# One score pass for long and group attention with softmax weights turned on TensorE, state values by DMA, and another merge of two batch streams

## The edit

Long and group attention now run the same one-pass sequence as self and cross attention: the scores of the stacked parts are computed once, with the sign turned, DVE writes them masked to pq with the row extreme, ACT exponentiates, PE transposes, ACT copies, PE multiplies. The second scores, the turned maxima with their DMAs, the rows of ones and zeros and ACT's mask writes are gone. In the state stage the mixes are made in the order v, w, r, k, g, each followed by its projection; the values go to DRAM and return broadcast over the rows by DMA; the sums are 32 rows wide in four column groups, which leaves the output in another order of features (the weights g and o are reordered on the host); the root of the group norm goes from ACT and a DVE reciprocal to a power on GpSimd. TURNS is new throughout.

```diff
 ATT = (
     ("sa", 16, 16, 16, S, "mul"),
     ("ca", 16, 16, 16, S, "mul"),
-    ("la", 16, 16, 16, 2 * S, "key"),
-    ("ga", 32, 8, 8, S, "add"),
+    ("la", 16, 16, 16, 2 * S, "sub"),
+    ("ga", 32, 8, 8, S, "sub"),
 )
 STREAMS = 2
 TILES = [h * 2 * k // 512 for _, h, _, _, k, _ in ATT]
-FOLD = (2, 3)
-FOLD_AT = NB * ATT[2][3]
-ZEROS = (FOLD_AT - NB * ATT[3][3]) * ATT[3][2] * ATT[3][4]
-ONES = 2 * max(ATT[a][2] * S for a in FOLD)
+STACKED = (2, 3)
...
         seq += [f"A{a}.{i}"] if i < n else []
         seq += [f"E{a}.{i - 1}"] if 0 <= i - 1 < n else []
         seq += [f"B{a}.{i - 3}"] if 0 <= i - 3 < n else []
-        seq += [f"P{a}.{(i - 8) // 4}", f"O{a}.{(i - 8) // 4}"] if i >= 8 and i % 4 == 0 else []
+        if i >= 8 and i % 4 == 0:
+            r, runs = (i - 8) // 4, ATT[a][4] // S
+            seq += [f"P{a}.{r}"]
+            if r % runs == runs - 1:
+                seq += [f"O{a}.{r // runs}"]
...
-def twice(a):
-
-    n, runs, seq = TILES[a], ATT[a][4] // P // 2, [f"A{a}.{i}" for i in range(TILES[a])] + [f"m{a}", f"M{a}", f"F{a}"]
-    for i in range(n):
-        if ATT[a][5] == "add":
-            seq += [f"G{a}.{j}" for j in range(0 if i == 0 else i + 1, min(i + 2, n))]
-        seq += [f"B{a}.{i}"]
-        if i % 4 == 1 and i >= 4:
-            seq += [f"P{a}.{i // 4 - 1}"]
-        if i % 4 == 3 and i // 4 % runs == 0 and i // 4 >= runs:
-            seq += [f"O{a}.{i // 4 // runs - 1}"]
-    return seq + [f"P{a}.{n // 4 - 1}", f"O{a}.{n // 4 // runs - 1}"]
...
-SHIFT = ["n4", "N4", "n5", "N5"] + [f"r{i}" for i in range(2)] + [f"f{i}" for i in range(5)] + ["r3", "r4"] \
-    + ["r4.r", "r4.k", "r4.v", "r4.g", "r5"] + ["r6", "R6", "r7", "R7", "r8", "r9", "R9", "r10", "r11", "n6", "N6"] \
+SHIFT = ["n4", "N4", "n5", "N5"] \
+    + ["r0", "r1", "f2", "r4.v", "f1", "r3", "r4", "f3", "r4.r", "f0", "r4.k", "f4", "r4.g", "r5"] + ["r6", "R6", "r7", "R7", "r8", "r9", "R9", "r10", "r11", "n6", "N6"] \
     + ["r12", "r13", "r14", "r15"]
-ATTEND = [once(0), once(1), twice(2), twice(3)]
+ATTEND = [once(a) for a in range(4)]
...
 TURNS = (
...
-    5, 1, 8, 1, 12, 1, 4, 1, 11, 1, 14, 1, 3, 1, 3, 2, 5, 1, 2, 4, 1, 4, 1, 1, 1, 5, 1, 2, 1, 7, 1, 13, 1, 1, 1, 1,
...
+    4, 1, 1, 1, 2, 1, 2, 1, 29, 1, 6, 1, 9, 1, 4, 1, 2, 1, 4, 1, 4, 3, 2, 5, 2, 8, 1, 14, 1, 7, 2, 1, 1, 7, 1, 1, 1,
...
 def tile_heads(a, i):
 
-    ht = 512 // ATT[a][4]
-    if ATT[a][5] == "mul":
+    if ATT[a][4] == S:
         return i // 2 % 2, i // 4 * 4 + i % 2 * 2
-    return divmod(i * ht, ATT[a][1])
+    return i // 4 % 2, i // 8 * 4 + i % 4
...
+MIXED = (2, 1, 3, 0, 4)
...
+                yield "r4.v"
+                sp.wait_ge(lin_act.sem, LIN_OUT[b, "v"])
+                sp.dma_start(z.scr_v.rearrange("(c p) t -> p c t", p=P), z.vT).then_inc(z.v_out.sem, 16)
+                sp.wait_ge(z.v_out.sem, z.v_out.at(it, 1))
+                for i in range(2):
+                    sp.dma_start(z.kv_a[i].rearrange("p j t -> p (j t)"),
+                                 z.scr_v.rearrange("(h o j) t -> h o (j t)", o=1, j=8)[16 * i:16 * i + 16]
+                                 .broadcast_to([16, 8, 8 * S])).then_inc(z.va_in.sem, 16)
+                for q in range(4):
+                    sp.dma_start(c2(z.vP)[32 * q:32 * q + 32], z.scr_v.rearrange("(g a c) t -> c g a t", a=2, c=4)[q]
+                                 ).then_inc(z.vp_in.sem, 16)
...
+                yield "R9"
+                pool.wait_ge(z.gv_ok.sem, z.gv_ok.at(it, 1))
+                pool.tensor_tensor(z.gr[:, :], z.gs[:, :], mhalf[:, :], ALU.pow).then_inc(z.gr_ok.sem, 1)
...
-                        k = ks[j if name == "la" else 0][0:FOLD_AT, (h0 if name == "la" else h0 + j) // per, :]
-                        mm = pe.matmul(t[:, j * S:j * S + S], qs[0:FOLD_AT, h0 if name == "la" else h0 + j,
+                        k = ks[j if name == "la" else 0][0:NB * hd, (h0 if name == "la" else h0 + j) // per, :]
+                        mm = pe.matmul(t[:, j * S:j * S + S], qs[0:NB * hd, h0 if name == "la" else h0 + j,
                                                                  qc * P:qc * P + P], k, start=True, stop=True)
                     mm.then_inc(sA_full.sem, 1)
 
...
-                def raw(i):
-
-                    g, s, c, pr = tiles[i]
-                    n = B_AT[z.b(it), a, i]
-                    t = psB[n % T_RING]
-                    if mode == "add":
-                        pe.wait_ge(z.sB_pre.sem, z.sB_pre.at(it, i + 1))
-                    elif n >= T_RING:
-                        pe.wait_ge(p_full.sem, n - T_RING + 1)
-                    if i == 0:
-                        pe.wait_ge(lin_dve.sem, LIN_OUT[z.b(it), name + "_m"])
-                        pe.wait_ge(z.fold_in.sem, z.fold_in.at(it, 2 * (FOLD.index(a) + 1)))
-                    for j in range(2):
-                        hh = 4 * g + 2 * pr + j
-                        mm = pe.matmul(t[:, j * S:j * S + S],
-                                       ks[c // 2][0:FOLD_AT + 2, hh // per, c % 2 * P:c % 2 * P + P],
-                                       qs[0:FOLD_AT + 2, hh, :], start=(j == 0 and mode != "add"), stop=True,
-                                       skip_group_check=True)
-                    mm.then_inc(sB_full.sem, 1)
-
                 def product(r):
 
-                    g, s = divmod(r, nch // 2)
+                    g, qc = divmod(r, keys // S)
                     n = R_AT[z.b(it), a, r]
                     pe.wait_ge(p_full.sem, B_AT[z.b(it), a, 4 * r + 3] + 1)
                     o = O_AT[z.b(it), a, g]
-                    if s == 0 and o >= 1:
+                    if qc == 0 and o >= 1:
                         pe.wait_ge(o_out.sem, o)
-                    for c in range(2):
+                    for c in range(nch):
                         for j in range(4):
-                            hh = 4 * g + j
-                            if mode == "mul":
-                                src = pt_query(n, c, j)
+                            if keys == S:
+                                src, to = pt_query(n, c, j), psO[32 * j:32 * j + 32, 0:S]
                             else:
-                                src = pt_tile(n, 2 * c + j // 2)[:, (j % 2) * S:(j % 2) * S + S]
-                            mm = pe.matmul(psO[32 * j:32 * j + 32, 0:S], z.value_columns(a, 2 * s + c, hh // per), src,
-                                           start=(s == 0 and c == 0), stop=(2 * s + c == nch - 1),
-                                           skip_group_check=True)
+                                src, to = pt_tile(n, j)[:, c * P:c * P + P], psO[32 * j:32 * j + 32, qc * P:qc * P + P]
+                            mm = pe.matmul(to, z.value_columns(a, c, (4 * g + j) // per), src,
+                                           start=(c == 0), stop=(c == nch - 1), skip_group_check=True)
                     mm.then_inc(pv_run.sem, 1)
...
-                for f in range(5):
-                    yield f"f{f}"
-                    t = lin(it, z, f"f{f}", "mx" if f == 0 else None)
+                def mixed(f):
+                    t = lin(it, z, f"f{f}", "mx" if f == MIXED[0] else None)
                     for i in range(2):
                         mm = pe.matmul(t[:, i * S:i * S + S], W["maa2"][:, 0, f * H + i * P:f * H + i * P + P],
                                        z.xxx[:, f // 4, :], start=True, stop=True)
                     mm.then_inc(lin_full.sem, 1)
 
-                yield "r3"
-                pe.wait_ge(z.xm_ok.sem, z.xm_ok.at(it, 2))
-                t = lin(it, z, "t1")
-                feat(t[:, 0:S], W["td1"], 0, z.xm[:, 1]).then_inc(lin_full.sem, 1)
-                yield "r4"
-                t = lin(it, z, "t2", "t1")
-                for i in range(2):
-                    mm = pe.matmul(t[:, i * S:i * S + S], W["td2"][:, 0, i * P:i * P + P], z.td,
-                                   start=True, stop=True)
-                mm.then_inc(lin_full.sem, 1)
-                for n, f in (("r", 3), ("k", 0), ("v", 2), ("g", 4)):
-                    yield f"r4.{n}"
-                    if n == "r":
-                        weights(it, 2, 1)
-                        pe.wait_ge(z.xm_ok.sem, z.xm_ok.at(it, 5))
-                    feats(it, z, n, W[n], 0, z.xm[:, f])
+                for k, (f, n) in enumerate(((2, "v"), (1, None), (3, "r"), (0, "k"), (4, "g"))):
+                    yield f"f{f}"
+                    mixed(f)
+                    if n:
+                        yield f"r4.{n}"
+                        if n == "v":
+                            weights(it, 2, 1)
+                        pe.wait_ge(z.xm_ok.sem, z.xm_ok.at(it, k + 1))
+                        feats(it, z, n, W[n], 0, z.xm[:, f])
+                        continue
+                    yield "r3"
+                    pe.wait_ge(z.xm_ok.sem, z.xm_ok.at(it, k + 1))
+                    t = lin(it, z, "t1")
+                    feat(t[:, 0:S], W["td1"], 0, z.xm[:, 1]).then_inc(lin_full.sem, 1)
```

(226 more changed lines are left out.)

99 lines of the change are left out of this document (27 added, 72 removed), and 38 rows, old and new, of tables (LIN_STEPS, TURNS).

## The computation

```python
x, ctx, masks = inputs                                     # x, ctx (4, 256, 256); a layer's output is the next one's x
...
def attention(q, k, v, mask):                              # layer 0: self, then cross attention, 16 heads of 16
    scores = jnp.einsum('bhqd,bhkd->bhqk', q, k) / jnp.sqrt(jnp.float32(HD))
    scores = scores * mask - 10000.0 * (1.0 - mask)
    probs = jax.nn.softmax(scores, axis=-1)
    return jnp.einsum('bhqk,bhkd->bhqd', probs, v)
...
# layer 1 ("long"): 16 heads of 16, keys = context and x (512), mask on the context keys, then an MLP
# layer 2 ("group"):
NH = 32
KVH = 8
scores = jnp.einsum('bkgld,bksd->bkgls', q, k) * scale
scores = scores + encoder_attention_mask[:, :, None, :, :]
attn = jax.nn.softmax(scores, axis=-1)
out = jnp.einsum('bkgls,bksd->bkgld', attn, v)
...
# layer 3 ("state"), 32 heads of 8:
xm = xa[:, :, None] + sx[:, :, None] * (maa_stack + xxx)
xk, xw, xv, xr, xg = (xm[:, :, j] for j in range(5))
w = jnp.exp(-jnp.exp(time_decay + jnp.tanh(xw @ td_w1) @ td_w2)).reshape(b, l, h, s_)
r = (xr @ Wr.T).reshape(b, l, h, s_)
k = (xk @ Wk.T).reshape(b, l, h, s_)
v = (xv @ Wv.T).reshape(b, l, h, s_)
g = jax.nn.silu(xg @ Wg.T)
def step(s, rkvw):
    r_t, k_t, v_t, w_t = rkvw
    a = k_t[..., :, None] * v_t[..., None, :]
    out = jnp.einsum('bhi,bhij->bhj', r_t, u * a + s)
    s = a + w_t[..., :, None] * s
    return (s, out)
...
og = ((og - m) / jnp.sqrt(va + 1e-05)).reshape(b, l, e) * gn_w + gn_b
x1 = x + og * g @ Wo.T
```

## The kernel as it stood

| | |
|---|---|
| median of 3 executions | 1222.39 us (1220.68 to 1234.35) |
| profiled execution | 1216.93 us, its span 1215.1 us |
| PE busy | 936.1 us (77%) |
| DVE busy | 701.9 us (58%) |
| ACT busy | 577.7 us (48%) |
| chain that ended last | PE 52%, DVE 26%, ACT 11%, DMA 5%, issue 4% |
| granted TensorE clock, mean | 0.883 |
| ACT exponential on pq, one pass, 256 columns | 256 of them, 115.7 us busy |
| ACT exponential from psB, second pass, 512 columns | 192 without bias, 592 ns mean; 64 with bias, 684 ns mean |
| ACT copy psB to pt, one pass, 512 columns | 128 of them, 75.0 us busy |

### Its profile

How to read it: one execution, slowest core, us unless ns; L and a number is a source line. 1 busy time by engine, 2 the same in 40 slices (tenths; PEclk the granted TensorE clock), 3 DMA queues, 4 the chain that set the end, 5 groups by cost and what they waited for, 6 DMA issues and landing times.

```text
span 1215.1 us, 15937 instructions
## 1 busy us (share of the span) xinstructions
PE 936.1 (77%) x5728; PEld 637.7 (52%) x5728; DVE 701.9 (58%) x2192; ACT 577.7 (48%) x1165; POOL 88.6 (7%) x112
## 2 busy tenths in 40 slices
PE   3989897877786869576788988877878757686765
PEld 2656575545454436464556666654464533354554
DVE  2779746555163744766676863646533447447575
ACT  1768654134533876231465764620626229771203
POOL 4000101100011000000020001011000100000000
PEclk9799989879988879888798998887788878997988
DMA  8001405321123000001040110315011210000000
GB/s 276 1 1 44 117 1 130 125 42 32 40 66 107 5 2 1 1 1 35 1 140 1 44 37 12 83 70 144 1 32 40 66 40 2 2 1 0 1 1 17
DMA packets 32765, 53.42 MB, mean 44 GB/s; under 512 B 4856, under 2 KB 25464, under 8 KB 31200
## 3 DMA queue, kind: packets, MB, share of 16 engines
q1 hardware_dynamic: 26176, 28.65, 9.8%
q0 software_dynamic: 5936, 21.63, 5.3%
q10 hardware_dynamic: 576, 2.13, 0.4%
HBM read 44.26 MB, written 7.95 MB: 43 GB/s over the span
## 4 chain that ended last, share of the span: by engine, by line
PE 52%; DVE 26%; ACT 11%; DMA 5%; issue 4%; POOL 1%; SPq 1%; POOLq 0%; DVEq 0%; ACTq 0%
PE psL L690 13%; PE psL L697 6%; PE psO L820 5%; PE psL L869 5%; PE psA L768 4%; DVE psA L1379 4%; ACT pt L1116 3%; PE psB L781 3%; DVE stk L1543 3%; PE psB L799 3%; PE psA L753 3%; PE psL L718 2%; DVE psA L1361 2%; PE psL L984 2%; DMA stk<-scr_q 2%
## 5 line engine op out<-in xcount | busy, mean ns | idle before, releaser
L1379 DVE CUSTOM_DVE_ANT_0 psA<-psA,pm 128x256 f32<-128x256 f32 (+1 forms) x384 | 185.8, 544 | 107.0 <-PE psA L753 106.3
L799 PE MATMUL psB<-stk 98*128 98x256 bf16 x512 | 104.4, 302 | 55.0 <-ACT psB L1099 28.7
L1088 ACT ACTIVATE pq<-pq,rmax 128x256 f32<-128x256 f32 x256 | 115.7, 502 | 43.6 <-DVE rmax L1369 42.7
L690 PE MATMUL psL<-actT,place 128*128 128x256 f32 x448 | 121.5, 429 | 14.1 <-DMA place<-in_W_w_co 5.5
L1116 ACT ACTIVATE pt<-psB 128x512 f32<-128x512 f32 x192 | 110.4, 592 | 45.6 <-PE psB L799 45.0
L753 PE MATMUL psA<-stk 96*128 96x256 bf16 x512 | 101.0, 307 | 37.3 <-DVE rmax L1379 27.1
L820 PE MATMUL psO<-pt,pm 128*32 128x256 f32 x1536 | 113.6, 417 | 10.9 <-ACT oh L1126 4.4
L690 PEld LDWEIGHTS psL<-actT,place 128*128 128x128 f32 x448 | 95.2, 219 | 35.5 <-issue 11.1
L799 PEld LDWEIGHTS psB<-stk 98*128 98x128 bf16 x512 | 41.2, 104 | 113.0 <-ACT psB L1099 56.1
L768 PE MATMUL psA<-stk 16*128 16x256 f32 (+1 forms) x512 | 83.2, 447 | 11.5 <-DVE rmax L1369 11.3
L781 PE MATMUL psB<-ident,pq 128*128 128x128 f32 x512 | 86.2, 302 | 5.4 <-ACT pt L1113 5.3
(11 more groups left out here) (167 smaller groups left out, 1490.9 us busy)
## 6 DMA issues: line engine op xcount, KB each, us to landing
place<-in_W_w POOLq DMA_DIRECT2D x4, 1024.0 KB, 6.7
place<-in_W_m POOLq DMA_DIRECT2D x4, 1024.0 KB, 6.5
scr_q<-stk SPq DMA_DIRECT2D x8, 384.0 KB, 2.7
stk<-scr_q SPq DMA_DIRECT2D x8, 384.0 KB
stk<-scr_q SPq DMA_DIRECT2D x8, 256.0 KB
place<-in_W_w_qkv POOLq DMA_DIRECT2D x2, 768.0 KB, 6.5
scr_kc<-stk SPq DMA_DIRECT2D x4, 384.0 KB, 2.7
stk<-scr_kc SPq DMA_DIRECT2D x4, 384.0 KB
```

The source lines that it names most:

```text
L690: mm = pe.matmul(t, w[:, kc, col:col + m], rhs[:, kc, :], start=(kc == 0), stop=(kc == n - 1))
L799: mm = pe.matmul(t[:, j * S:j * S + S], ks[c // 2][0:FOLD_AT + 2, hh // per, c % 2 * P:c % 2 * P + P], qs[0:FOLD_AT + 2, hh, :], start=(j ...
L1088: ins = act.activation(p[:, j * S:j * S + S], p[:, j * S:j * S + S], ACT.Exp, bias=z.rmax[:, col:col + 1], scale=-1.0)
L1379: ins = dve.tensor_tensor_reduce(t, t, madd, 1.0, NEG, ALU.add, ALU.max, z.rmax[:, qc * 32 + h0 + j:qc * 32 + h0 + j + 1])
```

## Forecast, written ahead of the run

PE was taken to carry most of the path in long and group attention, and two streams trading DVE and PE steps in the state stage: 1222 + 17 (attention) - 40 (state stage) - 15 (merge) = about 1184 us, range 1130 to 1238.

## Timing with the edit

Run time went down by 4.8%.

The kernel took 1165.41 us (median of 4, 1162.9 to 1168.75) against 1223.36 us of the kernel before (median of 4, run beside it): ratio 0.952, interval 0.948 to 0.956, so 58 us faster.

A forecast was written before the change was run, and what follows sets the result against it.

The forecast's parts named there:

- attention with its merge: Long and group attention in one pass plus the new merge of the streams: 17 us slower, less 15 us credited.
- the state stage: State stage: selecting matmuls go, sums in column groups, values by DMA, root off ACT; 40 us faster on the path.
- the merge as a separate 15 us: New interleaving of the two streams: 15 us faster, as one-pass attention leaves no stretch with only scores to give.
- the attention by itself: Long and group attention: more PE work against 58 us of idle before scores returned; 17 us slower in sum.
- the work of PE, priced without its clock: Attention on PE: about 172 us of transposes for 104.4 us of second scores, some 7 us more for products.
- the state stage without its root: State stage: selecting matmuls (35.6 us) go, sums drop from 31.8 to about 10 us; part of the 40 us.
- the root: Group norm's root in the state stage: leaves ACT with its table loads, counted within the 40 us.
- The strongest way to the other side: Group attention: ACT and PE block each other, none of 58 us returns; state stage waits on its DMA: 1245 us.

## Afterwards

### Why the prediction was right in sum and wrong in parts

The forecast was 1184 us (1130 to 1238), 38 us faster; measured were 58 us. The sign held, and the parts did not: attention with its merge was put at 2 us slower and gave 64 us; the state stage was put at 40 us faster and stands 5 us slower on its face (a ratio of 0.952 with it, 0.947 with that of before, their intervals overlapping), 39 us faster but for one instruction.

**Main cause.** One-pass long and group attention together with the merge made for it. With both, and the state stage of before, the kernel took 1156 us against 1219 us. Neither did it alone: the two passes under the new stagger took 1314 us, the one pass under the old stagger 1243 us. The trace says where it came from. PE's busy time rose from 936.1 to 959.7 us, and its idle time fell from 279.0 to 197.2 us. The new state stage on top changed the time by little (a ratio of 0.952 for 0.947): its 39 us of gain were eaten by the root of the group norm on GpSimd, which cost 44 us.

**Step that failed: the merge as a separate 15 us.** The forecast made the attention by itself 17 us slower (75 us more work for PE, 58 us of its waits returned) and credited the merge with 15 us. The attention by itself came out near that: one pass under the old stagger, carried over with the attention loops kept apart, was 22 us slower than the kernel before, with 62.6 us more busy time of PE, 42.6 us less idle time, and 54 us less idle before scores and transposes (97.7 to 43.9 us) where 58 us were forecast. The merge was worth not 15 but 87 us: the same instructions under the new one took a ratio of 0.947 for 1.018, with 39.0 us less busy and 39.2 us less idle. Yet it is no gain of its own, for it made the two passes 95 us slower; the waits before their second scores grew from 55.0 to 92.2 us. The likely reason is argued from the code: a one-pass loop fills the ring of four tiles in SBUF, so two such loops can hardly interleave, and the new merge lays projections, MLPs or a state stage of the other stream beside a loop. Both staggers were carried over from the other kernel, not tuned for it, so what a merge tuned anew for either attention would reach stays open.

**Step that was mis-sized: the work of PE, priced without its clock.** The forecast counted 75 us more (172 us of transposes and 7 us for products of half the columns, less 104 us of second scores); with both parts it was 23.6 us. The transposes added 161.6 us. The products didn't grow: 70.6 + 36.3 us against 113.6 us. Most of the rest is the clock. Its two levels are 1.2 and 2.4 GHz, a granted 0.5 and 1.0, and a stretch between is a mix. In the kernel before, projection matmuls of L690 took 634 ns (median of four, from 158 to 160 us) at the lower level and 379 ns (median of 36, from 160 to 180 us) at the upper. PE was busy at the lower level for 219.5 us before, for 205.2 us with one pass under the old stagger, and for 142.9 us with one pass under the new one. As an estimate, 40% (634 to 379 ns) to half of the busy time at the lower level is what the clock costs. Then the clock gave back 31 to 38 us from the kernel before to that with both parts, and 25 to 31 of the 39.0 us between the two staggers.

How waits bring the clock down shows in the kernel before, in the stretch at 0.69. PE waited there 3.7 us for DVE's masking in the first pass, and 3.9 us for the maxima's DMA behind it:

```profile
237.00:240.00 3.00, 0.70 (x3) 0.23 (x4) 2.93 (x8) 0.00 (x0) 0.00 (x0) 0.74 0.75 234
240.00:243.00 3.00, 2.84 (x10) 0.56 (x10) 3.00 (x11) 0.00 (x0) 0.00 (x0) 0.50 0.74 201
...
252.00:255.00 3.00, 0.14 (x2) 0.16 (x3) 0.22 (x1) 0.00 (x0) 0.00 (x0) 1.00 0.03 6
255.00:258.00 3.00, 1.78 (x12) 1.03 (x11) 1.41 (x4) 2.55 (x3) 0.00 (x0) 0.58 0.00 0
258.00:261.00 3.00, 3.00 (x15) 1.89 (x14) 1.83 (x5) 2.31 (x4) 0.00 (x0) 0.50 0.01 3
...
267.00:270.00 3.00, 2.47 (x31) 1.18 (x24) 1.42 (x4) 2.14 (x6) 0.00 (x0) 1.00 0.00 0
```

Behind each gap the clock is at 0.50 while PE is busy again (2.84 and 3.00 us of 3), and in the last row it is back at 1.00. In one pass, from 270 to 300 us, PE was busy 29.65 us of 30 at 1.00. The Trainium skill, "TensorE: Matmul & The Clock Gate", Part 1, says that the slow level is the default and sustained activity lifts it; these rows agree. Busy time in a window alone doesn't tell the clock: the changed kernel has 0.72 from 30 to 60 us with 28.96 us busy, and the kernel before has its lowest, 0.62, from 840 to 870 us with 24.18 us busy.

**Step that was right in size, under this merge alone: the state stage without its root.** 40 us were forecast, the root's table loads among them; 39 us were measured with the root on ACT in both (1156 to 1117 us). Under the old stagger the same parts cost 31 us, which the forecast had no term for, so the agreement is in part luck. Where the 39 us lie shows on the chain that ended last: the selecting matmuls and DVE's multiplications held 35.9 us of it, and the multiplications alone hold 11.4 us now; the sums held 27.6 us and hold 13.7 us now. Together that is 38.4 us. The sums of the four batches on the chain, with the state stage of before and with the new one (start, us, what):

```profile
490.56 7.84 PE psL L895 x32
...
566.92 5.42 PE psL L895 x16
...
1051.30 9.05 PE psL L895 x32
...
1120.68 5.25 PE psL L895 x16
```

```profile
479.81 3.44 PE psL L904 x32
...
544.24 3.68 PE psL L904 x32
...
1020.21 2.90 PE psL L904 x32
...
1079.45 3.68 PE psL L904 x32
```

The sums now all wait for both rows of scans, where some of them ran beneath the scans of the second row before. The two rows of scans of a batch start closer together, here in the last stream of the kernel before and of the changed one with the root back on ACT:

```profile
1160.12 5.26 DVE stk L1543 x8
...
1173.70 5.26 DVE stk L1543 x8
```

```profile
1061.59 5.26 DVE stk L1404 x8
...
1071.73 5.26 DVE stk L1404 x8
```

That is 13.6 us for 10.1 us. The values landed 9.4 us after their issue, and no wait on them shows.

**Step that failed: the root.** It was counted as ACT's table loads saved, with no duration for its new place. The only power in the profile before was of 2 columns, 0.70 us; that of 64 columns took 10.55 us and stood on the chain four times. Putting it back took the kernel from a ratio of 0.952 to 0.916, 44 us: 34 us are the instruction against 2.1 us on ACT and DVE. PE's busy time fell by 17 us with it, as its gaps got shorter and its clock went from 0.886 to 0.914; how much of the 10 us beside the instruction's 34 is this clock is not isolated.

**The strongest way to the other side** was ACT and PE blocking each other in group attention, and a wait for the values. It didn't happen: ACT's busy time rose by 85 us (the forecast had some 120) to 57% of the span, and PE waited 18.0 us for ACT's copies before 1536 transposes:

```profile
L732 PE MATMUL psB<-ident,pq 128*128 128x128 f32 x1536 | 249.4, 289 | 19.0 <-ACT pt L1007 18.0 <-ACT pq L997 0.7
```

That the time came so near the forecast is luck: two misses went opposite ways, 66 us too little credit for attention with its merge and 45 us too much for the state stage.

### What to carry to other kernels

Price a loop change together with the order it permits: the one-pass loop under the order of the two-pass kernel ended 22 us behind the kernel before, and the two-pass loop under the order of the one-pass kernel 95 us. Count what a change does to the gaps of TensorE as well as to its work, since closing them pays twice, in idle time and in the clock of the matmuls that stay. And take a duration by shape for every instruction that moves to another engine: a small operation of 2 columns says little about 64.

### What the runs showed of the hardware

- A power on GpSimd costs by the column: 128x2 took 0.70 us and 128x64 took 10.55 us, so, on a straight line between the two, (10.55 - 0.70) / 62 = 0.159 us for each further column, where an addition of 512 columns took 1.27 us on the same engine. The Trainium skill, "GPSIMD Engine Reference", section 3.1, gives 2.6 cycles a column at 1.2 GHz for a two-input addition, 1.1 us for 512 columns as an estimate; the trace agrees for the addition, and the power is over 60 times dearer a column than the addition beside it (0.159 for 0.0025 us).
- Column groups paid even at the lower clock. At the end of the last batch 32 float32 matmul instructions into four groups of 32 columns took 3.68 us at a granted clock of 0.50. Half as many at full width took 3.73 us at 1.00 in the kernel before, and 5.25 us at 0.70 with one-pass attention and the state stage of before. PE had been idle for over 9 us before the 32, and the clock was at 0.50 in that time too. The Trainium skill, "TensorEngine Tiling (Array Packing)", Key Properties, says that tiles work independently and can run in parallel; the trace agrees, here and in the busy time over the whole run (31.8 to 13.7 us for 128 instructions).
